# Four stages in one block: early loads, the key fold moved, down products first in a beat

## What was changed

All four stages stand in one block; one block at the end clears the semaphores. Constants are loaded once. The buffer `g` of `retrieve` is given out from the start and holds, until then, the first two experts' weights, the query weights and keys, and the weights of `cross`; they are loaded during tiles 10 to 17 of `attend`. The down and up tables are loaded in eight pieces of 1 MB during units 4 to 11 of `experts`. The key fold stands at the end of `attend`, with its copies on ACT. The zeros of the dispatch rows are written when `attend` reaches its first output tile, and its head loads come in the order of their use. The first two pairs of `retrieve` are loaded during `cross`. In a pair's first beat the down products stand ahead of the up sums, and the beat's first gelu waits for these sums. The diff, cut to its core:

```diff
+        self.g = self.sb("g", [128, 2, NC, 2 * P])
+        room = self.g[:, :, :, :].rearrange("p a c t -> p (a c t)")
+        self.w1 = room[:, 0:4096].rearrange("p (s h n) -> p s h n", s=2, h=DH)
+        self.w2 = room[:, 4096:6144].rearrange("p (s h n) -> p s h n", s=2, h=FT)
+        self.wq = room[:, 6144:10240].rearrange("p (s d) -> p s d", s=SETS)
+        self.ks = room[:, 10240:11264].rearrange("p (s k) -> p s k", s=SETS)
+        self.wraw = room[:, 11264:13312].rearrange("p (n h d) -> p n h d", n=4, h=DH)
+        self.wvs = room[:, 13312:13824].rearrange("p (h d) -> p h d", h=DH)
+        self.wvc = room[:, 13824:14336].rearrange("p (h d) -> p h d", h=DH)
+        self.wg = room[:, 14336:15360].rearrange("p (h d) -> p h d", h=2 * DH)
+        self.cn = room[:, 6144:9216].rearrange("p (s t d) -> p s t d", s=4, t=KT)
+        self.w_in = [self.sem(f"w_in{s}") for s in range(2)]
+        self.key_in, self.cross_in, self.table_in = self.sem("key_in"), self.sem("cross_in"), self.sem("table_in")
+
+    def tables(self):
+        self.dT, self.u_s = self.sb("dT", [128, DH, NC, 128]), self.sb("u_s", [128, NC, D])
+        self.xs, self.xl = self.sb("xs", [P, 2, 2, D]), self.sb("xl", [P, 2, D])
...
+            sp.dma_start(xt[:, 0, :], at(x, 0)).then_inc(x_in[0], 16)
+            sp.dma_start(cst[:, :], consts).then_inc(first_in, 16)
+            sp.dma_start(sh.gain[:, :], gates).then_inc(first_in, 16)
+            sp.dma_start(bias[:, :], bp).then_inc(first_in, 16)
+            whole(wq_s[:, :, :], wq, first_in)
+            whole(wk_s[:, :, :], wk, first_in)
+            sp.dma_start(ct[:, 0, :, :], ctxT[0:1, :, :].rearrange("a (h p) m -> p (a h) m", p=128)).then_inc(ct_in[0], 16)
+            whole(wv_s[:, :, :], wv, weights_in)
+            whole(wp_s[:, :, :], wp, weights_in)
+            whole(wg_s[:, :, :], wg, weights_in)
+            sp.dma_start(sh.nw[:, :], normT).then_inc(weights_in, 16)
+
+            def early(b):
+
+                if b in (10, 12):
+                    e = (b - 10) // 2
+                    sp.dma_start(sh.w1[:, e], ahead["w1"][e:e + 1, :, :].rearrange("a (h p) n -> p (a h) n", p=128)).then_inc(sh.w_in[e], 16)
+                if b in (11, 13):
+                    e = (b - 11) // 2
+                    sp.dma_start(sh.w2[:, e], ahead["w2"][e:e + 1, :, :].rearrange("a (h p) n -> p (a h) n", p=128)).then_inc(sh.w_in[e], 16)
+                if b == 14:
+                    sp.dma_start(sh.wq, ahead["pwq"].rearrange("(s p) d -> p s d", p=DK)).then_inc(sh.key_in, 16)
+                if b == 15:
+                    sp.dma_start(sh.ks, ahead["keysT"]).then_inc(sh.key_in, 16)
+                if b == 16:
+                    for n, name in enumerate(("wqc", "wks", "wkc", "wqs")):
+                        whole(sh.wraw[:, n], ahead[name], sh.cross_in)
+                if b == 17:
+                    whole(sh.wvs, ahead["wvsT"], sh.cross_in)
+                    whole(sh.wvc, ahead["wvcT"], sh.cross_in)
+                    whole(sh.wg, ahead["wgT"], sh.cross_in)
...
+                    early(b)
...
+            chain.done(pool.tensor_copy(sh.iotab[:, :], iota))
             pool.sem_inc(setup, 1)
-
             every = disp_d.rearrange("(p n a) d -> n p (a d)", p=T, n=8)
-            for n in range(8):
-                pool.dma_start(every[n], zeros[:, :]).then_inc(zeroed, 16)
 
             def step(out, route):
                 if out:
                     b, s, r = out.b, out.slot(2), out.round(2)
-                    hold(pool, xr_in[s], 16 * (r + 1), gpass)
+                    pool.wait_ge(xr_in[s], 16 * (r + 1))
+                    if b == 0:
+                        for n in range(8):
+                            pool.dma_start(every[n], zeros[:, :]).then_inc(zeroed, 16)
                     pool.tensor_tensor(xr[:, s, :], xr[:, s, :], bias[:, :], ALU.add).then_inc(xr_done, 1)
...
+            act.wait_ge(cset_ps, 1)
+            for n in range(4):
+                e = act.copy(sh.cw[:, n // 2, (n % 2) * 512:(n % 2 + 1) * 512], pSE[:, n, :])
+            e.then_inc(cw_done, 1)
...
+            pe.wait_ge(sh.key_in, 32)
+            pe.wait_ge(e_done, B * KT)
+            for h in range(DH):
+                for q in range(SETS):
+                    mm = pe.matmul(pSE[:, h * 2 + q // 8, (q % 8) * KEYS:(q % 8 + 1) * KEYS], sh.wq[:, q, h * 128:(h + 1) * 128], sh.ks[:, q, :],
+                                   start=True, stop=True)
+            mm.then_inc(cset_ps, 1)
+            pe.wait_ge(cw_done, 1)
...
+            def early(b):
+
+                if b == 2:
+                    sp.dma_start(sh.br[:, :, :], ahead["brows"]).then_inc(sh.cross_in, 16)
+                    sp.dma_start(sh.bc[:, :, :], ahead["bcols"].rearrange("(h p) n -> p h n", p=128)).then_inc(sh.cross_in, 16)
+                    sp.dma_start(sh.win[:, :, :], ahead["interp"]).then_inc(sh.cross_in, 16)
+                if 4 <= b < 8:
+                    part = slice((b - 4) * 8, (b - 3) * 8)
+                    sp.dma_start(sh.dT[:, :, part, :].rearrange("p h c e -> p h (c e)"),
+                                 downT[:, part, :].rearrange("(h p) c e -> p h (c e)", p=128)).then_inc(sh.table_in, 16)
+                if 8 <= b < 12:
+                    part = slice((b - 8) * 8, (b - 7) * 8)
+                    sp.dma_start(sh.u_s[:, part, :], up.rearrange("(p c) d -> p c d", p=128)[:, part, :]).then_inc(sh.table_in, 16)
+                if b == 12:
+                    clear(sp, old)
 
             def step(tile):
                 b, s = tile.b, tile.slot(2)
-                if tile.place % PER == 0:
+                if tile.place % PER == 0 and b >= 2 * PER:
...
+                    if b in (6, 8):
+                        pair = (b - 6) // 2
+                        sp.wait_ge(x3_out[0], 16 * (2 + pair))
+                        sp.wait_ge(x3_out[1], 16 * (1 + pair))
+                        sp.dma_start(sh.xs[:, pair], x3_v[pair:pair + 1].rearrange("a p t d -> p (a t) d")).then_inc(sh.x_in[pair], 16)
...
+            sp.sem_inc(c_over, 1)
 
         @block.gpsimd
         def _(pool):
-            pool.memset(eps[:, :], LN_EPS).then_inc(setup, 1)
-            pool.wait_ge(setup, 1)
             pool.memset(onerow[:, :], 1.0).then_inc(setup, 1)
+            pool.memset(root[:, :], -0.5).then_inc(setup, 1)
             pool.wait_ge(setup, 2)
-            pool.memset(root[:, :], -0.5).then_inc(setup, 1)
-            pool.wait_ge(setup, 3)
+            for s in range(2):
+                pool.wait_ge(sh.y_out[s], 32 * (UNITS // 2))
+            pool.sem_inc(b_over, 1)
...
             v.wait_ge(wset_ps, 1)
+            v.wait_ge(b_over, 1)
...
-            pe.wait_ge(w_in, 192)
+            pe.wait_ge(sh.cross_in, 160)
+            pe.wait_ge(sh.y_done, 2 * UNITS)
+            pe.wait_ge(setup, 2)
...
-                if load:
+                if load and load.b > 1:
                     b, s = load.b, load.slot(2)
                     need(xl_done, b - 1)
                     sp.dma_start(xs[:, s], pair(x3_v, b)).then_inc(x_in[s], 16)
-                    if isinstance(b, int) and b == 0:
-                        sp.dma_start(dT[:, :, :, :], downT.rearrange("(h p) c e -> p h c e", p=128)).then_inc(table_in, 16)
-                        sp.dma_start(u_s[:, :, :], up.rearrange("(p c) d -> p c d", p=128)).then_inc(table_in, 16)
...
+                            if n == 0 and u == 0:
+                                free(act, u_first, d.b - 1)
...
+                        if p.b == 0:
+                            act.wait_ge(sh.c_over, 1)
...
-            pe.wait_ge(w_in, 96)
-            for h in range(DH):
-                for q in range(SETS):
-                    mm = pe.matmul(wbank[h][:, q // 8, (q % 8) * KEYS:(q % 8 + 1) * KEYS], wq_s[:, q, h * 128:(h + 1) * 128], ks[:, q, :],
-                                   start=True, stop=True)
-            mm.then_inc(cset_ps, 1)
-            pe.wait_ge(cset_done, 1)
+            def sums(up, n):
+                s = up.slot(2)
+                if n == 0:
+                    pe.wait_ge(w_done, (up.b + 1) * GO)
+                    free(pe, y_done, up.b)
+                for c in range(n * CG, (n + 1) * CG):
+                    for h in range(DH):
+                        mm = pe.matmul(bU[:, h * 2 * P:(h + 1) * 2 * P], u_s[:, c, h * 128:(h + 1) * 128], g[:, s, c, :],
+                                       start=c == 0 and h == 0, stop=c == NC - 1 and h == DH - 1)
+                if n == 0:
+                    mm.then_inc(u_first, 1)
+                if n == GO - 1:
+                    mm.then_inc(u_ps, 1)
+
+            def products(k, n):
+                s = k.slot(2)
+                for u in range(2):
+                    at_u = (k.b * GO + n) * 2 + u
+                    if n == 0 and u == 0:
+                        if isinstance(k.b, int) and k.b == 0:
+                            pe.wait_ge(sh.table_in, 128)
```

(104 more changed lines are left out.)

222 lines of the change are left out of this document (65 added, 157 removed).

## The program it belongs to

```python
def _L0_xattn_ref(x, y, Wq, Wk, Wv, Wp, bp):          # 16 heads of 16
    q, k, v = split_heads(x @ Wq), split_heads(y @ Wk), split_heads(y @ Wv)
    attn = softmax(einsum('bhid,bhjd->bhij', q, k) * SCALE)
    return merge_heads(einsum('bhij,bhjd->bhid', attn, v)) @ Wp + bp

def _L0_ffn_ref(hidden_states, Wg, W1, W2):           # 8 experts, 2 per token, 1120 places each
    top_v, top_i = top_k(x @ Wg.T, 2)
    gates = softmax(top_v)
    exp_batches = zeros((E, cap, d)).at[flat_e, pos_safe].set(x[tok], mode='drop')
    inp, gate = split(einsum('ecd,edf->ecf', exp_batches, W1), 2)
    exp_out = einsum('eci,eid->ecd', gelu(inp) * gate, W2)
    return segment_sum(gates * exp_out[flat_e, pos], tok)

def _L1_xattn_ref(char_emb, subword_emb, ...):        # attention both ways, then a gate
    char2sub = softmax(Q_char @ K_sub.T * scale) @ V_sub
    sub2char = interp(softmax(Q_sub @ K_char.T * scale) @ V_char)
    gate = sigmoid(concat(char2sub, sub2char) @ Wg.T + bg)
    return gate * char2sub + (1 - gate) * sub2char

def _L1_ffn_ref(x, w_q, keys, expert_down, expert_up, norm_w):   # 8 heads, 64 x 64 keys, 4096 experts
    xn = rmsnorm(x, norm_w)
    q = (xn @ w_q.T).reshape(b, t, H, 2, DK)
    s1, i1 = top_k(q[..., 0, :] . keys[:, :, 0, :], 8); s2, i2 = top_k(q[..., 1, :] . keys[:, :, 1, :], 8)
    fs, fi = top 8 of the 64 sums s1 + s2, and their experts
    hidden = gelu(einsum('btd,bthkd->bthk', xn, expert_down[fi])) * relu(fs)
    return einsum('bthk,bthkd->btd', hidden, expert_up[fi])

x = x + tanh(g_xattn[0]) * _L0_xattn_ref(layernorm(x), ctx, ...)
x = x + tanh(g_ffn[0])   * _L0_ffn_ref(layernorm(x), ...)
x = x + tanh(g_xattn[1]) * _L1_xattn_ref(layernorm(x), ctx, ...)
x = x + tanh(g_ffn[1])   * _L1_ffn_ref(layernorm(x), ...)
```

## Baseline

| what | before |
|---|---|
| time, median of 3 runs (lowest to highest) | 2768.84 us (2768.5 to 2769.59) |
| the profiled execution's own time, and its span | 2766.85 us, 2765.1 us |
| mean granted TensorE clock | 0.965 |
| busy: TensorE matmuls, weight loads | 2541.7 us (92%), 1929.6 us (70%) |
| busy: DVE, ACT, POOL | 1702.1 us (62%), 779.0 us (28%), 217.7 us (8%) |
| up sums, down products of `retrieve` | 410.8 us, 409.7 us |
| bytes moved, mean rate | 140.81 MB, 51 GB/s |

### Profiler output for the unedited kernel

The page is one execution under the profiler, slowest core; times in us unless marked ns, Lnnn a source line. Parts: engine busy times, 40 slices in busy tenths (PEclk is TensorE's granted clock), DMA queues, the critical chain, the costliest instruction groups (busy, mean ns, idle before and its releaser), DMA issues. The chain is left out here.

```text
span 2765.1 us, 64464 instructions
## 1 busy us (share of the span) xinstructions
PE 2541.7 (92%) x26614; PEld 1929.6 (70%) x26614; DVE 1702.1 (62%) x5255; ACT 779.0 (28%) x1715; POOL 217.7 (8%) x297
## 2 busy tenths in 40 slices
PE   7999999998579999769999968899999999999999
PEld 4556656655356767557878756688888888888887
DVE  3667766666422222137777735977787777777783
ACT  3444444444211111013333324222222222222210
POOL 1011111111100000022222100000000000000000
PEclk9999999999589999979999979999999999999999
DMA  5122222221022222143333340000000000000000
GB/s 195 38 44 51 46 47 44 43 49 33 24 92 96 67 94 75 40 116 90 106 92 104 89 178 10 8 14 13 3 14 14 13 13 14 13 13 9 10 10 13
DMA packets 112581, 140.81 MB, mean 51 GB/s; under 512 B 26213, under 2 KB 102066, under 8 KB 111010
## 3 DMA queue, kind: packets, MB, share of 16 engines
q1 hardware_dynamic: 102050, 103.65, 13.6%
q0 software_dynamic: 10240, 33.04, 3.8%
HBM read 99.89 MB, written 36.76 MB: 49 GB/s over the span
## 5 line engine op out<-in xcount | busy, mean ns | idle before, releaser
L1527 PE MATMUL dbank<-g,u_s 128*128 128x256 f32 x1792 | 410.8, 383 | 14.4 <-DVE g L1492 14.4
L1543 PE MATMUL dbank<-xnT_d,dT 128*128 128x256 f32 x1792 | 409.7, 382 | 6.6 <-ACT g L1340 6.6
L1527 PEld LDWEIGHTS dbank<-g,u_s 128*128 128x128 f32 x1792 | 336.6, 191 | 81.2 <-issue 21.0
L1543 PEld LDWEIGHTS dbank<-xnT_d,dT 128*128 128x128 f32 x1792 | 343.2, 192 | 59.1 <-ACT g L1340 7.9
L383 DVE TENSOR_REDUCE mx<-bankse 112x4 f32<-112x1500 f32 x128 | 220.5, 1722 | 201.6 <-PE bankse L493 201.6
L1340 ACT ACTIVATE g<-dbank 128x512 f32<-128x512 f32 x224 | 133.2, 596 | 514.7 <-PE dbank L1543 514.7
L311 ACT ACTIVATE probs<-bankse 125x1792 f32<-125x1792 f32 x96 | 159.7, 1663 | 314.6 <-PE bankse L508 314.6
L794 PE MATMUL ebankh<-rowsT,w_s 128*128 128x384 f32 (+1 forms) x768 | 246.5, 479 | 0.0
L794 PEld LDWEIGHTS ebankh<-rowsT,w_s 128*128 128x128 f32 x768 | 145.0, 191 | 89.8 <-issue 1.4
L1492 DVE TENSOR_TENSOR g<-wbank,g 128x512 f32<-128x512 f32 x224 | 144.2, 686 | 88.6 <-PE wbank L1563 81.5
L1563 PEld LDWEIGHTS wbank<-hotw,hotp 64*128 64x128 bf16 x10752 | 141.9, 92 | 41.1 <-issue 34.3
(11 more groups left out here) (242 smaller groups left out, 3786.5 us busy)
## 6 DMA issues: line engine op xcount, KB each, us to landing
ct<-in_ctxT SPq DMA_DIRECT2D x32, 375.0 KB, 3.4
ct_c<-in_ctxT SPq DMA_DIRECT2D x32, 375.0 KB, 3.3
cn<-in_ctx SPq DMA_DIRECT2D x32, 375.0 KB
disp_d<-zeros POOLq DMA_DIRECT2D x8, 1120.0 KB, 16.6
w_s<-in_w SPq DMA_DIRECT2D x8, 1024.0 KB, 5.4
x_d<-x SPq DMA_DIRECT2D x64, 112.0 KB, 6.7
rows<-disp_d SPq DMA_DIRECT2D x24, 256.0 KB, 6.6
eout_d<-y POOLq DMA_DIRECT2D x24, 256.0 KB, 2.9
```

The costliest lines, as they stand in the source:

```text
L1527: mm = pe.matmul(bU[:, h * 2 * P:(h + 1) * 2 * P], u_s[:, c, h * 128:(h + 1) * 128], g[:, s, c, :], start=c == 0 and h == 0, stop=c == NC ...
L1543: mm = pe.matmul(bD[u][:, cc * 2 * P:(cc + 1) * 2 * P], dT[:, h, c, :], xnT[:, s, h, :], start=h == 0, stop=h == DH - 1)
```

## A guess before measuring

It took the kernel as four stages in a row, TensorE busy 92% of the span and idle at the seams between; 9 + 25 + 31 + 12 + 1 = 78 us off 2769 gave 2691 us, range 2670 to 2716.

## Measured

| | before | after |
|---|---|---|
| time, median (lowest to highest), same chip | 2768.67 us (2765.7 to 2769.59) | 2702.68 us (2698.87 to 2703.57) |
| the profiled execution's own time, and its span | 2766.85 us, 2765.1 us | 2702.72 us, 2700.9 us |
| mean granted TensorE clock | 0.965 | 0.977 |

The account below looks back on a forecast made before the run.

Parts of the forecast that it names:

- Gap after the first stage: Between first stage and experts: the key fold moves into TensorE's wait for reloaded rows, ending near 766 us; some 9 us back.
- Gap before the cross stage: Between experts and cross: weights loaded a stage early, gathers still wait for last stores; first tile at 1177 us, 25 us less.
- Gap before the last stage: Between cross and retrieval: barrier, key load and fold go, the first pair's normalisation, about 6.5 us, stays; 31 us less.
- Down products first: Inside the retrieval: down products cover the sums' wait for the last weighted g in 12 pairs; 12 us of 14.4.
- The way to a slower kernel: In the experts: 8 MB of tables hold up row loads, 4 us in each of 24 units, so 2787 us; slower 0.04.
- The start gains about 1 us: At the kernel's start: a gain of about 1 us, the last term of the sum.

## Review

### Why the prediction was right, and where it was wrong

The forecast was 2691 us, faster by 78, with a range of 2670 to 2716; the kernel took 2702.68 us. The main cause of the gain is that TensorE's three gaps between the stages shrank, by 9.3, 22.9 and 31.4 us: 63.6 of the 64.2 us by which the profiled span fell. Of this 41.0 us are loads and the key fold that left the last two gaps: so much came back there when they were put back (12.8 and 28.2 us), and the fold costs 3.3 us in the first gap, where it now stands. The other 25.9 us came with the single block, and with the loads that no longer stand ahead of the first expert rows; no run parted these two. The new order of work in the last stage gave 13.4 us more, and a first stage that grew by 12.2 us took nearly as much back. With the key load and the fold put back alone the kernel took 2724.92 us, 22 more than after; with the cross weights loaded late again 2717.36, 15 more; with the old pair order 2722.08, 19 more (18.3, 14.4 and 15.5 by the ratios to the kernel before, timed beside each).

- **Gap after the first stage: 9 us forecast, 9.3 measured.** The sum let the 13.91 us fold end about when the rows are in. With the fold moved away the rows let TensorE start 12.8 us after the stage's end; with it, 16.1. So the fold now ends the gap, as the sum had it, and is hidden but for 3.3 us. What the gap gave is not the fold's: by the traces 6.5 us are the block's end and start, and 6.1 the loads that stood ahead of the rows.
- **Gap before the cross stage: 25 forecast, 22.9 measured.** The weights were named as the reason; loading them late again costs 12.8 us in the trace. The other 10 us came with the single block: before, 8.5 us passed between the experts' last copy and the next stage's first load, and without the block's end 0.03. What was to stay was put down to the gathers of expert rows, 14.4 us; 16.35 stayed, and by the trace the weight products and the copies of their results end it. So the size was nearly right, the loads were half of it, and the reason for the rest was another.
- **Gap before the last stage: 31 forecast, 31.4 measured.** Only the normalisation was to stay, some 6.5 us, and 6.36 stayed. With load and fold put back the gap is 34.6 us against 37.8 before: here the block and the constants were worth 3.2 us.
- **Down products first: 12 forecast, 13.4 measured.** The sums' wait fell from 14.4 to 2.3 us, and with the old order it is back at 14.3. Up to the last pair the gain is 16.3 us, more than the wait alone: 1.17 us in a common pair, 4.0 in the first full one. Of this 2.9 were lost in the last 128 up sums (30.81 us instead of 27.89), at a mean granted clock of 0.89 instead of 1.00. With the old order put back the last stage was 16.9 us longer up to the last pair.
- **The way to a slower kernel did not come.** The 8 MB of tables were to hold up the rows of 24 expert units; the experts take 388.40 us against 387.59.
- **The step that failed is "The start gains about 1 us".** It saw the head of the first stage alone, and took the 32 tiles behind it as unchanged. The head did gain 2.9 us in the profile of after; in those of the five experiments with the same head it gained up to 2.7 us, or lost 0.3. The tiles grew, and the stage ended 12.2 us later. About 7 us of it are a collision: GpSimd's bias addition slid 0.09 us ahead, level with the normalisation that TensorE waits for, and that took 0.92 us instead of 0.40 in 19 of 32 tiles; all 32 together took 23.1 us, and 16.2 before, when 9 were long. With the addition ordered behind the normalisation alone, all 32 took 0.40 or 0.41, the stage ended 8.5 us earlier and the kernel took 2692.70 us, against 2691 forecast. What had moved GpSimd were two semaphore increments that the diff dropped beside its waits; put back, 25 of 32 normalisations were short, and the kernel took 2697.72 us, with an interval that overlaps that of after. The third tile adds 6.0 us: the zeros, written later, fill the DMA engines into it, and TensorE stands for 4.0 us. With the zeros at the head again it takes 20.82 us instead of 26.83, and the kernel 2697.98 us, with overlapping intervals here too. The rest, some 2 us, stands beside the early loads: the three tiles during which they begin take 22.2 to 23.2 us instead of 21.5 to 22.1, 3.1 us in all; that it is theirs was not tried. Between two profiles the end of this stage differed by 3.9 us with the same code, so the smaller of these parts are less sure than the 8.5 us.

### What to carry to other kernels

A gap between stages is a sum of terms that are bought apart: the block's end and start (8.5 us at one gap here, at most 3.2 at another), the loads at a head, and work that needs nothing of the stage before. Read each from the timeline, and look for the place where the work waits for something else anyway: a fold of 13.9 us cost 3.3 there. And when a diff touches the waits or marks of an engine that is off the path, look which operation of its neighbour it will then start beside: where two meet in tile after tile, order them by a wait instead of leaving it to a tenth of a microsecond.

### What was not expected of the hardware

- **VectorE and GpSimd in each other's way.** A 112x256 f32 normalisation that takes 0.40 us alone took 0.92 when a GpSimd addition of 0.74 us started 0.02 us after it in the record, and 0.82 when it started 0.21 us after an addition of 0.88. Both ended some 0.15 us after the addition. In the trace the loser is not seen to wait: its record is longer at an unchanged start. The Trainium skill, "SBUF — State Buffer", section "Who interferes with whom", has it that an operation of VectorE in a mode with two ports and one of GpSimd share a pair of ports, that the first to issue holds it for the whole instruction, and that the other blocks fully. By that rule the long normalisation should end just after the addition, and the traces agree, with 0.15 and 0.16 us; which of the two was first cannot be read from starts that lie 0.02 us apart, and that these normalisations run in a mode with two ports is not in the traces.
- **TensorE standing while the DMA engines are full.** With the zeros written during the third tile (DMA share 1.00, 346 GB/s) TensorE stood 4.00 us at the end of that stretch, with no releaser in the profile, and 3.45 to 4.27 us in the five experiments that write them there, too; in the kernel with the zeros at the head (share 0.99, 333 GB/s, in the first tiles) it did not. In each of the six a packet of 16 KB on a DMA queue of instructions begins during the stand, and TensorE goes on 2.3 to 2.5 us later. So instructions that come late are a likely reason; no run tests it.
- **A lower clock in the last burst.** The last 128 up sums, a stretch in which TensorE does nothing else, ran at a mean granted clock of 0.89 after and of 1.00 before. After, the clock was at the lower of its two levels (1.2 GHz) for nearly all of the first 7 us, with a mean of 0.53, and had been at the full 2.4 GHz in the 24 us before them, of which TensorE was busy for 22.6: windows of after, then of before.

```profile
2664.00:2671.00 7.00, 6.34 (x16) 5.14 (x17) 0.60 (x2) 0.00 (x0) 0.00 (x0) 0.53 0.22 67
2664.00:2695.00 31.00, 30.34 (x127) 26.27 (x128) 0.60 (x2) 0.00 (x0) 0.00 (x0) 0.89 0.05 15
```

```profile
2731.00:2761.00 30.00, 28.47 (x132) 24.66 (x132) 0.80 (x2) 0.59 (x1) 0.00 (x0) 1.00 0.06 18
```

In the six experiments the burst took between 29.3 and 30.95 us, longer than before with the old pair order too; why is open.
